# Routed tokens turned by a transposing DMA instead of by TensorE

### Which function is being tuned?

```python
# x: [16, 512, 256] f32, adj: [16, 512, 512] int; 8 heads, 8 experts, top 2, inter 512
def attention(x):                       # graph attention with a gated mix
    scores = q @ k.T / sqrt(32)         # per head, masked where adj is 0
    c = softmax(scores) @ v
    gate = sigmoid(concat([c, x]) @ Wg.T + bg)
    return gate * x + (1 - gate) * c

def ffn(x):                             # over 8192 tokens
    w, idx = top_k(softmax(x @ router_w), 2);  w = w / sum(w)
    out = sum over the two experts e of w_e * ((silu(x @ Wg[e]) * (x @ Wu[e])) @ Wd[e])
    return out + (silu(x @ Sg) * (x @ Su)) @ Sd

x = x + attention(layernorm(x))
x = x + ffn(layernorm(x))
```

### What was edited?

A token is scattered as one row of 264 words: a line of the 256 low 16-bit halves and two words, then a line of the 256 high halves, four 16-bit places and the four words of weights, expert and number (`xs`). GpSimd writes the two lines with two copies per batch, behind the normalization. A routed block is loaded by a transposing DMA of 16-bit elements, whose rows are the lines in turn: a token's low and high half come to lie side by side, so that the buffer holds turned 32-bit words, in the layout of the shared blocks. The four words of each token come with a small second load (`xm`). The transposes on TensorE and their semaphore are gone; ScalarE and VectorE split the block from SBUF, as they do for shared blocks.

```diff
@@ -969,15 +970,20 @@
             pool.iota(tok_i[:, :], [[P, NT]], base=0, channel_multiplier=1).then_inc(s_const, 1)
             pool.wait_ge(s_half, 1)
 
+            xs_half = xs[:, :, :].bitcast(U16)
+            xn2_half = xn2[:, :, :].bitcast(U16).rearrange("p i (d h) -> p i d h", h=2)
+
             def scatter(A, j):
 
                 if j == 0:
                     pool.wait_ge(s_rt, A * RT + RT_IDX)
                     pool.nop().then_inc(s_held_pool, 1)
+                    pool.wait_ge(s_halves, A * 2 + 2)
+                    pool.wait_ge(s_gap, 1)
                 i, k = j // 2, j % 2
                 pool.indirect_dma_start(
                     out=xg_dram, out_offset=bass.IndirectOffsetOnAxis(ap=idx[:, i, k:k + 1], axis=0),
-                    in_=xn2[:, i, :], in_offset=None).then_inc(s_scat, 16)
+                    in_=xs[:, i, :], in_offset=None).then_inc(s_scat, 16)
 
             def at(b, p):
                 par, att, pre, post = flags(b)
@@ -1015,11 +1021,18 @@
                     pool.tensor_tensor(rstd2[:, :], vr2[:, :], mhalf[:, :], ALU.pow).then_inc(s_rstd2, 1)
                 if post and p == POOL_AT["xn2"]:
                     pool.wait_ge(s_rstd2, A + 1)
+                    if A > 0:
+                        pool.wait_ge(g_full, unit(b - 1, "X1") + 1)
+                        pool.nop().then_inc(s_held_pool, 1)
+                        pool.wait_ge(s_halves, A * 2)
+                    for i in range(NT):
+                        pool.tensor_scalar(xn2[:, i, :], x1[:, i, :], mv2[:, i, 0:1], rstd2[:, i:i + 1],
+                                           ALU.subtract, ALU.mult).then_inc(s_xn2, 1)
                     pool.wait_ge(s_scat, A * 16 * 2 * NT)
                     pool.nop().then_inc(s_held_pool, 1)
-                    for i in range(NT):
-                        pool.tensor_scalar(xn2[:, i, 0:D], x1[:, i, :], mv2[:, i, 0:1], rstd2[:, i:i + 1],
-                                           ALU.subtract, ALU.mult).then_inc(s_xn2, 1)
+                    pool.wait_ge(s_xn2, A * NT + NT)
+                    for h in range(2):
+                        pool.tensor_copy(xs_half[:, :, XW * h:XW * h + D], xn2_half[:, :, :, h]).then_inc(s_halves, 1)
             return at, scatter
 
         return Attention(sync, tensor, scalar, vector, pool, unit, RT, s_done, t_free, t_full, pv, s_rt, g_full, g_free,
...
@@ -1273,8 +1287,12 @@
                 c = place_of(r)
                 row = sp.value_load((htab_r if is_half(r) else tab_r)[0:1, c:c + 1], min_val=0,
                                     max_val=UNUSED + (HB if is_half(r) else 0))
-                sp.dma_start(xb[s][:, 0:tl, :], xg_dram[bass.ds(row, P * tl)].rearrange("(p i) d -> p i d", i=tl)
-                             ).then_inc(s_xb[s], 16)
+                tokens = xg_dram[bass.ds(row, P * tl)]
+                halves = tokens.bitcast(U16).rearrange("t (h c) -> (t h) c", h=2)
+                words = flat(s).bitcast(U16).rearrange("p (k w) -> p k w", k=KF)
+                sp.dma_start_transpose(words[:, :, 0:2 * P * tl], halves[:, 0:D]).then_inc(s_xb[s], 16)
+                sp.dma_start(xm[s][:, 0:tl, :], f32(tokens)[:, XW - 4:XW].rearrange("(i p) c -> p i c", p=P)
+                             ).then_inc(s_xm[s], 16)
 
             def weights():
 
@@ -1306,10 +1324,8 @@
                     sp.wait_ge(s_th, TH_N)
                 sp.wait_ge(s_wl, 3 if n <= SH else parts(n - 1, False) + 3)
                 load_weights(n + 1, 1 - s)
-                if n <= SH:
-                    sp.wait_ge(x_lo, n * KF)
-                else:
-                    sp.wait_ge(x_full, (n - SH) * KF)
+                sp.wait_ge(x_lo, n * KF)
+                if n > SH:
                     sp.wait_ge(s_tk, (n - SH) * TK)
                 sp.nop().then_inc(s_held_sp, 1)
                 if n == SH - 1:
@@ -1361,17 +1377,6 @@
             return weights, first, second, body, end
 
         def tensor(pe):
-            def turn(n, s):
-                pe.wait_ge(s_xb[s], (n - s) * 8 + 16)
-                for k in range(KF):
-                    if n > SH:
-                        pe.wait_ge(x_lo, n * 2 + k - 1)
-                    elif k == 0:
-                        pe.wait_ge(s_tb, 1)
-                    for i in range(tiles(n)):
-                        last = pe.transpose(TB[k][:, P * i:P * i + P], xb[s][:, i, P * k:P * k + P], ident[:, :])
-                    last.then_inc(x_full, 1)
-
             def split(out_, lh, ll, rh, rl, first, last):
 
                 pe.matmul(out_, lh, rh, start=first, stop=False)
...
@@ -1429,8 +1434,6 @@
                     count_tokens()
                 gate_up(n, s, q, shared)
                 if q == 1:
-                    if after is False:
-                        turn(n + 1, 1 - s)
                     if before is not None:
                         down(n - 1, 1 - s, before)
                 if n == NBLK - 1 and q == MT - 1:
@@ -1439,17 +1442,13 @@
             return quarter
 
         def scalar(act):
-            def high(n, s, shared):
-                if shared:
-                    act.wait_ge(s_xb[s], (n - s) * 8 + 16)
-                    if not isinstance(n, int) or n >= 2:
-                        act.wait_ge(u_full, (n - 1) * MT)
+            def high(n, s):
+                act.wait_ge(s_xb[s], (n - s) * 8 + 16)
+                if n >= 2:
+                    act.wait_ge(u_full, (n - 1) * MT)
+                cols = P * tiles(n)
                 for k in range(KF):
-                    if not shared:
-                        act.wait_ge(x_full, (n - SH) * 2 + k + 1)
-                    cols = P * tiles(n)
-                    act.activation(xh[s][:, k, 0:cols],
-                                   flat(s)[:, BLOCK * k:BLOCK * k + BLOCK] if shared else TB[k][:, 0:cols],
+                    act.activation(xh[s][:, k, 0:cols], flat(s)[:, BLOCK * k:BLOCK * k + cols],
                                    ACT.Copy).then_inc(x_hi, 1)
 
             def out_(n, s, first):
...
@@ -1529,12 +1528,11 @@
             def low_routed(n, s, part):
                 low(s, part, parts(n, False))
 
-            def low_x(n, s, shared):
+            def low_x(n, s):
                 for k in range(KF):
                     dve.wait_ge(x_hi, n * 2 + k + 1)
                     cols = P * tiles(n)
-                    dve.tensor_tensor(xl[s][:, k, 0:cols], flat(s)[:, BLOCK * k:BLOCK * k + BLOCK] if shared else
-                                      TB[k][:, 0:cols], f32(xh[s][:, k, 0:cols]), ALU.subtract).then_inc(x_lo, 1)
+                    dve.tensor_tensor(xl[s][:, k, 0:cols], flat(s)[:, BLOCK * k:BLOCK * k + cols], f32(xh[s][:, k, 0:cols]), ALU.subtract).then_inc(x_lo, 1)
 
             def mul(n, s, m):
                 k0 = n * MT + m
@@ -1564,19 +1562,19 @@
                 r, tl = n - SH, tiles(n)
                 t0 = r * TK
                 c = place_of(r)
-                dve.wait_ge(s_xb[s], (n - s) * 8 + 16)
+                dve.wait_ge(s_xm[s], (n - SH - s) * 8 + 16)
                 if n >= SH + RING:
                     dve.wait_ge(s_acc, acc(r - RING + 1))
                 if n > SH:
                     dve.wait_ge(s_tk, t0)
                 dve.nop().then_inc(s_held_dve, 1)
                 dve.tensor_copy(own[:, :], (hef if is_half(r) else tef)[:, c:c + 1]).then_inc(s_tk, 1)
-                dve.tensor_copy(ix[n % RING][:, 0:tl], xb[s][:, 0:tl, WT]).then_inc(s_tk, 1)
+                dve.tensor_copy(ix[n % RING][:, 0:tl], xm[s][:, 0:tl, WT]).then_inc(s_tk, 1)
                 dve.wait_ge(s_tk, t0 + 2)
-                dve.scalar_tensor_tensor(out=wa[:, 0:tl], in0=xb[s][:, 0:tl, WE], scalar=own[:, 0:1],
-                                         in1=xb[s][:, 0:tl, W0], op0=ALU.is_equal, op1=ALU.mult).then_inc(s_tk, 1)
-                dve.scalar_tensor_tensor(out=wb[:, 0:tl], in0=xb[s][:, 0:tl, WE], scalar=own[:, 0:1],
-                                         in1=xb[s][:, 0:tl, W1], op0=ALU.not_equal, op1=ALU.mult).then_inc(s_tk, 1)
+                dve.scalar_tensor_tensor(out=wa[:, 0:tl], in0=xm[s][:, 0:tl, WE], scalar=own[:, 0:1],
+                                         in1=xm[s][:, 0:tl, W0], op0=ALU.is_equal, op1=ALU.mult).then_inc(s_tk, 1)
+                dve.scalar_tensor_tensor(out=wb[:, 0:tl], in0=xm[s][:, 0:tl, WE], scalar=own[:, 0:1],
+                                         in1=xm[s][:, 0:tl, W1], op0=ALU.not_equal, op1=ALU.mult).then_inc(s_tk, 1)
                 dve.wait_ge(s_tk, t0 + 4)
                 dve.tensor_tensor(wt[n % RING][:, 0:tl], wa[:, 0:tl], wb[:, 0:tl], ALU.add).then_inc(s_tk, 1)
 
...
@@ -1747,11 +1745,11 @@
     tokens = nb * n
 
     region = tokens + BLOCK
-    assert XW == d + 4 and n == BLOCK
+    assert XW == d + 8 and n == BLOCK
     xn_dram = nc.dram_tensor("xn_dram", (tokens, d), F32, kind="Internal").ap()
     x1_dram = nc.dram_tensor("x1_dram", (tokens, d), F32, kind="Internal").ap()
```

(50 more changed lines are left out.)

### What does the profiler show before the change?

How to read it: one execution, slowest core, us unless ns; L and a number is a source line. 1 busy time by engine, 2 the same in 40 slices (tenths; PEclk the granted TensorE clock), 3 DMA queues, 4 the chain that set the end, 5 groups by cost and what they waited for, 6 DMA issues and landing times. The chain is left out here.

```text
span 1761.3 us, 35940 instructions
## 1 busy us (share of the span) xinstructions
PE 1710.9 (97%) x12469; PEld 1449.3 (82%) x12469; DVE 1295.5 (74%) x3217; ACT 1087.1 (62%) x2477; POOL 647.5 (37%) x479
## 2 busy tenths in 40 slices
PE   5999999999999999998999999999999999999996
PEld 4678888778788887786888888889898989898886
DVE  4678888888888888887555655777777777777773
ACT  3998888998988889988433333334434443444342
POOL 0135544444555444444211000043344434343343
PEclk8999999999999999999999999999999999999999
DMA  4555565655555666644333356355565556555653
GB/s 148 137 143 154 167 183 167 175 165 172 168 157 164 184 169 172 173 141 141 121 100 132 102 175 216 121 167 159 138 179 154 158 146 174 151 153 159 168 127 36
DMA packets 140946, 269.19 MB, mean 153 GB/s; under 512 B 15072, under 2 KB 92256, under 8 KB 135776
## 3 DMA queue, kind: packets, MB, share of 16 engines
q1 hardware_dynamic: 113760, 230.45, 42.5%
q0 software_dynamic: 26592, 35.67, 9.9%
q10 hardware_dynamic: 416, 0.79, 0.2%
HBM read 141.99 MB, written 74.52 MB: 123 GB/s over the span
## 5 line engine op out<-in xcount | busy, mean ns | idle before, releaser
L1243 POOL DMA_INDIRECT out_x<-yb,ix x142 | 248.0, 1746 | 558.2 <-ACT yb L1466 457.1
L890 DVE CUSTOM_DVE_ANT_0 pf<-bank,bias_q 128x512 f32<-128x512 f32 x512 | 348.9, 687 | 135.2 <-PE bank L523 131.4
L1478 ACT ACTIVATE ah<-am 128x512 fp32r<-128x512 f32 (+1 forms) x220 | 133.1, 605 | 425.4 <-DVE am L1546 425.4
L655 ACT ACTIVATE pf<-pf,nmax 128x512 f32<-128x512 f32 x512 | 374.2, 731 | 28.7 <-DVE nmax L890 28.2
L1377 PE MATMUL bank<-xh,wh 128*128 128x512 f32 (+1 forms) x880 | 334.8, 381 | 0.9 <-ACT pt L643 0.9
L1378 PE MATMUL bank<-xl,wh 128*128 128x512 f32 (+1 forms) x880 | 334.5, 380 | 0.0
L1379 PE MATMUL bank<-xh,wl 128*128 128x512 f32 (+1 forms) x880 | 334.1, 380 | 0.0
L534 PE MATMUL bank<-ident,pf 128*128 128x128 f32 x2048 | 311.8, 274 | 5.7 <-DVE pt L882 3.6
L534 PEld LDWEIGHTS bank<-ident,pf 128*128 128x128 f32 x2048 | 251.7, 141 | 60.8 <-issue 20.3
L643 ACT ACTIVATE pt<-bank 128x512 f32<-128x512 f32 x480 | 288.5, 601 | 9.3 <-PE bank L534 7.7
L1549 DVE TENSOR_TENSOR al<-am,ah 128x512 fp32r<-128x512 f32 (+1 forms) x220 | 146.8, 667 | 147.6 <-ACT ah L1478 147.6
(11 more groups left out here) (210 smaller groups left out, 3092.0 us busy)
## 6 DMA issues: line engine op xcount, KB each, us to landing
raw<-in_w_all SPq DMA_DIRECT2D x39, 1536.0 KB, 7.0
stack<-qk SPq DMA_DIRECT2D x378, 128.0 KB, 2.4
xb<-xg_dram SPq DMA_DIRECT2D x32, 520.0 KB, 8.0
adj_i<-in_adj SPq DMA_DIRECT2D x32, 512.0 KB, 4.4
xn<-in_x SPq DMA_DIRECT2D x16, 512.0 KB, 6.4
xn_dram<-xn SPq DMA_DIRECT2D x16, 512.0 KB, 2.8
xp<-in_x SPq DMA_DIRECT2D x16, 512.0 KB, 6.7
xnp<-xn_dram SPq DMA_DIRECT2D x16, 512.0 KB, 7.8
```

Source lines behind the costliest of these rows:

```text
L655: act.activation(pf[i][:, :], pf[i][:, :], ACT.Exp, bias=nmax[:, i:i + 1], scale=-1.0, accum_out=den[:, g, tq, j:j + 1]).then_inc(p_exp, 1)
L890: dve.tensor_tensor_reduce(pf[r][:, :], S[p % 2][:, :], bias_q[1 - par][:, tq, :], -SCALE, -3.0 * MASKED, ALU.add, ALU.min, nmax[:, r:r + ...
L1243: pool.indirect_dma_start(out=out, out_offset=bass.IndirectOffsetOnAxis(ap=ix[n % RING][:, i:i + 1], axis=0), in_=yb[s][:, i, :], in_offse ...
L1478: act.activation(ah[s][:, m, 0:cols], am[m % 2][:, 0:cols], ACT.Copy).then_inc(s_ah, 1)
```

### How long did it take before?

| | |
|---|---|
| median of 3 runs | 1765.62 us |
| profiled execution, its own time | 1763.22 us |
| span of the profile | 1761.3 us |
| busy share PE, DVE, ACT, POOL | 97%, 74%, 62%, 37% |
| PE busy, 1100 to 1400 us | 300.00 of 300.00 us |
| PE busy, 1400 to 1721 us | 321.00 of 321.00 us |
| DMA share of those two stretches | 0.54, 0.56 |
| `xb<-xg_dram`, 512 tokens, median issue to landing | 8.0 us |
| `raw<-in_w_all`, 1536 KB, median issue to landing | 7.0 us |

### What was expected?

TensorE was taken to bound the routed blocks; 1765.6 us less 37.4 us for the transposes gave 1728.2 us, and 1 us for disturbance made 1729 us, range 1721 to 1772 us.

### Did it help?

Change in run time: -1.6%.

The changed kernel took 1737.57 us (median of 4 runs, 1735.67 to 1738.29) against 1765.53 us before in the same comparison: a ratio of 0.9838, with an interval of 0.9827 to 0.985, so 28.0 us faster. Its profiled execution took 1737.94 us, its span is 1736.2 us.

What follows compares the result with a forecast made beforehand.

Steps and rivals of the forecast that it cites:

- TensorE sets the end of the routed blocks: In the routed blocks, TensorE is the bound: its matmul groups show no idle time ahead between 1100 and 1721 us.
- The size of the gain, 37.4 us from the transposes' busy time: On TensorE, 37.1 us for 282 transposes of routed tokens, scaled to 284, is the whole gain: 37.4 us.
- A disturbance of 1 us: An allowance of 1 us added to the forecast time, tied to no place in the kernel.
- The transposing load, off the path: Routed blocks' token load: may take twice the plain landing (7.7 us median, 9.2 us most) and still be early.
- The feared 27 us of landing: Strongest way to a slower kernel: transposing DMA lands after 27 us, 4 us late in 39 blocks, about 1884 us.
- The slack of 22 to 24 us: A routed block's load is issued 22 to 24 us before TensorE turns it.
- twice the longest plain landing: Routed token loads: a transposing load may take twice the plain landing, at most 9.2 us, and still be early.
- ScalarE and VectorE at nearly equal cost from SBUF: Both engines read the turned words from SBUF instead of PSUM, at nearly equal cost.
- GpSimd's copies in idle time: Two copies in each of 16 batches, behind the normalization: some 4.8 us, against 19 us idle per batch.

### Why was the prediction right in direction and range, and too high in its gain?

The forecast was 1729 us, from 1721 to 1772 us, against 1765.6 us before; the measured time is 1737.57 us, 28.0 us below the kernel before where 36.6 us were forecast.

**The main cause.** TensorE's transposes of routed tokens held up a stream of matmuls that never waited, by 31 us, and the change takes them away. Summed over 39 routed blocks, the time from the last gate or up matmul to the second matmul of the down product fell from 44.09 to 12.78 us, by 31.3 us. With the turning alone left out of the kernel before, and neither the new DMA nor the copies in it, this sum fell by 31.0 us and the time was 1740.97 us, 25.3 us below; with every transpose done twice the time was 1797.26 us, 31.0 us above.

**From 31 us to 28 us.** In the profiled executions the expert part, from its first gate matmul to the end of TensorE's last matmul, fell from 913.06 to 883.11 us, by 29.9 us: 31.3 us from the turning, less 4.1 us that TensorE now waits for VectorE, and some 2.7 us by a faster pace of the other matmuls, 1.7 us of it in the shared blocks, whose cause is open. The attention ahead of it took 4.6 us longer in these two executions; a paragraph below comes to that. That the steps up to the first matmul of the down product alone shrank by 27.99 us, almost the measured 28.0 us, is chance.

**TensorE sets the end of the routed blocks: right.** It was busy all of 1100 to 1400 us before and 299.38 of these 300 us after.

**The size of the gain, 37.4 us from the transposes' busy time: this step failed.** The prediction took the busy 37.1 us of 282 transposes, scaled them to 284, and called that the whole gain. On the path they were 31 us. In busy time an instruction counts until its modelled end, and the next one has by then begun: eight transposes were busy for 1.03 us, yet without them the down product's second matmul starts only 0.88 us sooner. The Trainium skill, "Perfetto Trace Analysis", section "Identifying the Most-Contended Engine", calls the busy share of matmuls a poor measure of how close a kernel is to its roofline, since they are pipelined. This trace agrees that it misleads, with 1.03 us of busy time for 0.88 us of stream.

**A disturbance of 1 us: this step failed too.** TensorE lost 4.1 us at twelve waits for VectorE's product in the routed blocks, where it lost none before; with the turning alone left out it lost 4.6 us, and with every transpose done twice none. So the waits come with the missing transposes, and the new load and the copies have no part in them. VectorE has the same work in a shorter block (it was busy for 226 of the 300 us before and 236 after), and at each wait the product comes right behind the splitting of weights. That the shorter block is the reason, and not the split of tokens out of SBUF, which also comes with the missing transposes, is argued; that split takes VectorE the same time in both.

**The transposing load, off the path: right.** The tile's loads landed in 10.3 us at the median and 14.0 us at most, and a routed load is issued 22.9 to 27.1 us before ScalarE first reads it. With a plain load in its place in the changed kernel the time was 1738.16 us, the same, though the DMA share was 0.61 to 0.63 instead of 0.81. The feared 27 us of landing did not come. The slack of 22 to 24 us was read from the first and the last load alone; over all 39 it was 17.9 to 24.8 us before, so that twice the longest plain landing, 18.4 us, would have been early by the changed kernel's slack, but not in every block by the slack of the kernel before. The Trainium skill, "DMA: Bandwidth & Descriptors", section "Specifications", states that transfers under 512 B do not run at line rate. The trace fits that: packets under 512 B were 33873 with the plain load and 107200 with the transposing one, and the DMA share rose at equal GB/s; no run here takes the size of packets apart from the turning.

**ScalarE and VectorE at nearly equal cost from SBUF: right.** The split of 512 columns took ScalarE 0.62 us instead of 0.59 us, and VectorE 0.68 us in both.

**GpSimd's copies in idle time: right, and priced too high.** One took 1.03 us, not 2.4 us. The changed kernel's attention ended about 4.6 us later than that of the profiled execution before, but this is not the copies: with the turning alone left out, and no copies, its last score matmul started at 834.88 us, against 835.17 us in the changed kernel and 830.52 us before; with every transpose done twice, and the attention as before, at 833.45 us. Some 3 us of it had come before the first copy, at 123.8 us: between 30 and 60 us the granted clock was 0.84 in both and 0.90 before. The profiled execution before, 1763.22 us, also lies some 2 us under its kernel's median, so the two profiles alone show 25.3 us of gain, not 28.0.

### What carries over to other kernels?

What an instruction in a saturated stream of matmuls costs is the step from start to start, with its neighbours, not its busy time; here that is 0.88 us against 1.03 us for eight transposes, and doing them twice measures it in one run. A slower transfer costs nothing while it lands before its slack is used, so a DMA with idle time and two blocks of lead is a good place for work that a saturated engine does. When a gain falls short, check first whether it was all there, before a culprit is sought; then look for an engine that was just fast enough before. Here 31 us of the 37 us were there, and waits for VectorE, which never held TensorE up before, took 4 us back.

### What was not expected of the hardware?

The matmuls of the shared blocks, which no kernel here changes, came at two paces. From 870 to 1080 us the mean step of a 128x512 matmul was 0.2313 us before and 0.2286 us after; a shared block took 16.82 us on the mean of two before, with the turning left out and with the turning done twice, but 16.66 us in the changed kernel and in its form with a plain load. It goes with the buffers of the changed kernel (256 words for a token in `xb`, one more tile, and so other addresses), and from the down product of the first shared block to that of the fourteenth it is 1.7 us (227.4 us before, 225.7 us in the changed kernel), about half of the 3 us by which leaving the turning out fell short of the changed kernel. That the addresses are the cause is argued, not shown; no run moved buffers alone.

One DMA that transposes 512 KB of 16-bit halves occupied the issuing queue for 6.5 us at the median, and up to 9.3 us, where the plain issue took 0.34 us. SyncE had that time here, but the next load on its queue goes out that much later: the first transposing load was issued at 1081.2 us, the small load behind it at 1087.9 us.
